# Cross-attention of 64 batches on one core: two batches share a DRAM line and a double slot in SBUF

## The chip, the cores and the metric

The kernel runs on one core of a Trainium2 chip. The metric is the device time of one launch in microseconds (us). Three runs of the kernel before took 360.30, 360.42 and 360.69 us; the median is 360.42.

## The reference

For each of 64 batches, x is 512 x 512 (rows x features) and ctx_1024 is 77 x 512 (keys x features), both float32:

```python
scores  = jnp.einsum('brd,bfd->brf', H_real, H_fake)
weights = jax.nn.softmax(scores, axis=-1)
context = jnp.einsum('brf,bfd->brd', weights, H_fake)
return H_real + context
```

H_real is x, H_fake is ctx_1024. No scale and no mask. The host lays the inputs out before the launch and turns the output back after it.

## The kernel before

One batch is one step of a software pipeline. The host puts x of a batch, transposed, and behind it the transposed context into one DRAM array `xcT` of 128 partition lines: 2048 floats of x and 4 x 77 floats of context, padded to 2368 floats, 9472 bytes a line. The result of a batch is a block of 128 lines of 8192 bytes in `outT`.

SBUF has eight input slots (`xc_sb`) and eight output slots (`out_sb`); batch b uses slot b mod 8. `Batch` holds a batch's slot, parity and round.

SP (the engine of the `sync` block) issues the loads. Batch 0 comes in five parts, batches 1 to 7 in one DMA each; then `reload` waits until the batch that used the slot eight batches ago is added completely (`chunk_added`, four chunks a batch) and issues the next load. At the end SP stores batches 62 and 63 chunk by chunk (`store_by_chunk`, four DMAs of 256 KB each) and waits for all stores. All of this goes over DMA queue q1. ACT issues the stores of batches 0 to 61 over queue q10 (`store`, L345 to L348), two steps behind the scores.

In step t each engine does this, in this order:

- PE: transposes of the context of batch t-1 (L277); the scores of batch t, 64 matmuls (L267), behind a wait for that batch's load; transposes of the probabilities of t-1 (L287); context matmuls of t-2 (L300), one chunk after the other.
- ACT: copies of the transposed probabilities and the context, the exponentials of batch t (L358), and the store of t-2.
- DVE: the maximum of batch t (L416), the low parts of the split operands (L396), the reciprocal (L424) and the four additions of x to the context of t-2 (L391). Before the first addition of a batch it waits until the store from the same output slot, eight batches ago, has landed.
- POOL: after a wait for the load of batch t+1, it normalises the probabilities of t (L224) and copies the context columns of t+1 (L209, L210).

Every engine runs seven steps written out, then seven rounds of an eight-step loop (SP and DVE cut their rounds a little otherwise), then the rest.

Of the kernel before, what the change touches and what calls it, by code (L numbers as in the profile page):

```python
# [35 lines left out]
F32 = mybir.dt.float32  # L36
# [5 lines left out]
P = 128  # L42
UNROLL = 8
Q = 32
H = 64
DMA = 16
WARM = 12
KEYS = 77
TILES = 4
CHUNKS = 4  # L50
LINE = 64


class Batch:


    def __init__(self, i, offset):
        assert offset >= 0
        self.index = i * UNROLL + offset
        self.slot = offset % UNROLL  # L60
        self.parity = offset % 2
        self.round = i + offset // UNROLL
        self.offset = offset


def cross_attention(nc, xcT, outT):
    B, _, W = xcT.shape
    K, T, C = KEYS, TILES, CHUNKS
    R = T * P
    Z = K - Q  # L70
    assert 2 * Q < K < 3 * Q and K + Z <= P and R == C * P
    assert UNROLL % 2 == 0 and C * R * 4 <= 4 * 2048


    PEEL = (B - 1) % UNROLL
# [3 lines left out]
    with ExitStack() as stack:  # L79
        def sbuf(name, shape, dtype=F32):  # L80
            return stack.enter_context(nc.sbuf_tensor(name, shape, dtype))
# [4 lines left out]
        def semaphore(name):  # L86
            return stack.enter_context(nc.semaphore(name))


        xc_sb = [sbuf(f"xc_sb{s}", [P, W]) for s in range(UNROLL)]  # L90
        x_sb = [slot[:, 0:T * R].rearrange("p (t c r) -> p t c r", t=T, c=C) for slot in xc_sb]
        ctxT_sb = [slot[:, T * R:T * R + C * K].rearrange("p (c k) -> p c k", c=C) for slot in xc_sb]

        out_sb = [sbuf(f"out_sb{s}", [P, C * R]) for s in range(UNROLL)]
# [15 lines left out]
        ctx_ps = psum("ctx_ps", [P, 512])  # L110
        context = [psum(f"context{c}", [P, R]) for c in range(C)]

        x_loaded = [semaphore(f"x_loaded{s}") for s in range(UNROLL)]
        first_ctx_loaded = semaphore("first_ctx_loaded")
        first_loaded = [None] + [semaphore(f"first_loaded{t}") for t in range(1, T)]
        stored = [semaphore(f"stored{s}") for s in range(UNROLL)]
# [20 lines left out]
        context_ready = semaphore("context_ready")  # L137
        chunk_added = semaphore("chunk_added")

        def tiles(bank):  # L140
            return bank[:, 0:T * K].rearrange("p (t k) -> p t k", t=T)

# [11 lines left out]

        @block.sync
        def _(sp):
            def load(b):
                if b.offset > 0:
                    sp.dma_start(xc_sb[b.slot][:], xcT[b.index]).then_inc(x_loaded[b.slot], DMA)
                    return  # L160

                sp.dma_start(xc_sb[0][:, T * R:W], xcT[0, :, T * R:W]).then_inc(first_ctx_loaded, DMA)
                for t in range(T):
                    rows = slice(t * R, t * R + R)
                    sp.dma_start(xc_sb[0][:, rows], xcT[0, :, rows]).then_inc(first_loaded[t] if t else x_loaded[0], DMA)

            def store_by_chunk(b):

                for c in range(C):
                    sp.wait_ge(chunk_added, b.index * C + c + 1)  # L170
                    part = slice(c * R, c * R + R)
                    sp.dma_start(outT[b.index, :, part], out_sb[b.slot][:, part]).then_inc(stored[b.slot], DMA)
# [7 lines left out]
            for t in range(UNROLL):  # L180
                load(Batch(0, t))

            rounds = B // UNROLL - 1
            with sp.Fori(0, rounds) as i:
                for u in range(UNROLL):
                    reload(i, UNROLL + u)
            for t in range(UNROLL + rounds * UNROLL, B):
                reload(0, t)

            for t in range(B - 2, B):  # L190
                store_by_chunk(Batch(0, t))

            for s in range(UNROLL):
                by_chunk = s in ((B - 2) % UNROLL, (B - 1) % UNROLL)
                stores = len(range(s, B, UNROLL)) + (C - 1 if by_chunk else 0)
                sp.wait_ge(stored[s], stores * DMA)

        @block.gpsimd
        def _(pool):
            nc.gpsimd.memset(identity[:], 0.0).then_inc(identity_zeroed, 1)  # L200

            pool.wait_ge(identity_zeroed, 1)
            nc.gpsimd.affine_select(out=identity[:], in_=identity[:], compare_op=ALU.not_equal, fill=1.0,
                                    base=0, pattern=[[-1, P]], channel_multiplier=1).then_inc(identity_ready, 1)

            def arrange_ctx(b):

                cols, source = ctx_cols[b.parity], ctxT_sb[b.slot]
                nc.gpsimd.tensor_copy(cols[:, :, 0:K], source[:])  # L209
                nc.gpsimd.tensor_copy(cols[:, :, K:K + Z], source[:, :, Q:K]).then_inc(ctx_cols_ready, 1)  # L210

            def wait_for_sums(b):
                if b.offset >= 2:

                    pool.wait_ge(probs_turned, b.index - 1)

                pool.wait_ge(inv_sum_ready, b.index + 1)

            def normalise(b):

                scale = inv_sum[b.parity][:].unsqueeze(2)
                for cols, keys in ((slice(0, K), slice(0, K)), (slice(K, K + Z), slice(Q, K))):
                    source = exps[b.parity][:, :, keys]
                    last = nc.gpsimd.tensor_tensor(probs[b.parity][:, :, cols], source,  # L224
                                                   scale.to_broadcast(list(source.shape)), ALU.mult)
                last.then_inc(probs_ready, 1)

            def step(i, t):

                b = Batch(i, t + 1)  # L230
                pool.wait_ge(x_loaded[b.slot], b.round * DMA + DMA)
# [12 lines left out]
        @block.tensor  # L244
        def _(pe):
# [9 lines left out]
            def score(b):  # L255
                if b.offset == 0:
                    pe.wait_ge(first_ctx_loaded, DMA)
                pe.wait_ge(x_loaded[b.slot], b.round * DMA + DMA)
                if b.offset >= 2:

                    pe.wait_ge(exps_ready, b.index - 1)
                for t in range(T):
                    if b.offset == 0 and t > 0:
# [56 lines left out]
        def _(act):  # L320
# [56 lines left out]
        def _(dve):  # L377
# [67 lines left out]
            for c in range(2):  # L445
                add(Batch(0, B - 2), c)
# [34 lines left out]
```

## Time and profile before

| what | us |
|---|---|
| median of three runs | 360.42 |
| the profiled execution | 360.58 |
| its span | 358.7 |
| PE busy | 340.2 (95%) |
| DVE busy | 277.4 (77%) |
| ACT busy | 268.1 (75%) |
| POOL busy | 116.9 (33%) |
| DMA queue q1 (loads, last stores) | 53.4% of 16 engines |
| DMA queue q10 (stores) | 43.1% of 16 engines |

The span is the profiled execution from its first to its last instruction or landing; the execution's own time is 1.9 us more. The share of a DMA queue is the time its packets took, of the time of 16 DMA engines. A transfer of 128 lines is 128 data packets, eight on each engine, and 16 small packets that raise its semaphore. PE's clock was granted in full (0.996 in the mean).

### The profile page before, as it was taken

To read this page: it belongs to the slowest core of one execution; us is meant where nothing else is said; L and a number is where in the kernel's file an instruction comes from. 1 tells how busy PE (TensorE), PEld (TensorE's weight loads), DVE (VectorE), ACT (ScalarE), POOL (GpSimd) and SP (SyncE) were. 2 spreads that over 40 slices of the span, in tenths; PEclk is the share of its full clock that TensorE was granted. 3 is DMA by queue.
4 is the path that set the end of the run, shared out by engine and by line. 5 is a ranking of instruction groups with operands and counts; after the bars stand their busy time and mean duration, and the time that the engine had idled before them with its cause. 6 is when DMAs were issued, how large, how long until landed. Compare 5 with 4: busy or idle time off the path is not lost.

```text
span 358.7 us, 13808 instructions
## 1 busy us (share of the span) xinstructions
PE 340.2 (95%) x5132; PEld 294.3 (82%) x5132; DVE 277.4 (77%) x519; ACT 268.1 (75%) x833; POOL 116.9 (33%) x262
## 2 busy tenths in 40 slices
PE   8899999999999999999999999999999999999972
PEld 6788888888888888888888888887888878878851
DVE  1387888878888888888888888778777787787883
ACT  1787787778778877877787788777687787776860
POOL 1432443344234324433442343242332433423310
PEclk9999999999999999999999999999999999999998
DMA  7999999999999999999999999999999999998466
GB/s 249 430 412 426 422 427 422 423 424 425 429 427 425 427 426 425 426 432 426 427 425 425 428 429 426 425 426 428 426 429 425 427 427 424 428 430 348 164 274 214
DMA packets 19888, 144.93 MB, mean 404 GB/s; under 512 B 2208, under 2 KB 2336, under 8 KB 3872
## 3 DMA queue, kind: packets, MB, share of 16 engines
q1 hardware_dynamic: 10944, 79.70, 53.4%
q10 hardware_dynamic: 8928, 65.02, 43.1%
q8 instruction: 10, 0.16, 0.2%
q14 instruction: 6, 0.05, 0.0%
HBM read 77.59 MB, written 67.11 MB: 403 GB/s over the span
## 4 chain that ended last, share of the span: by engine, by line
PE 60%; DMA 30%; DVE 3%; ACT 3%; issue 2%; POOL 0%; DVEq 0%; ACTq 0%; SPq 0%; POOLq 0%
DMA xc_sb<-xcT 30%; PE scores L267 27%; PE context L300 19%; PE pT_ps L287 7%; PE ctx_ps L277 5%; DVE out_sb L391 2%; ACT exps L358 2%; PE context L249 2%; ACT pT L323 1%; DVE pT L396 0%; POOL probs L224 0%; DVE ctx L396 0%; DVEq L79 0%; ACTq L79 0%; DVE inv_sum L424 0%
## 5 line engine op out<-in xcount | busy, mean ns | idle before, releaser
L323 ACT ACTIVATE pT<-pT_ps 96x512 fp32r<-96x512 f32 (+2 forms) x192 | 113.5, 591 | 69.5 <-PE pT_ps L287 67.2
L391 DVE TENSOR_TENSOR out_sb<-context,xc_sb 128x512 f32<-128x512 f32 x256 | 164.3, 684 | 0.5
L267 PE MATMUL scores<-xc_sb 128*64 128x77 f32 x4096 | 152.6, 231 | 6.5 <-DMA xc_sb<-xcT 6.5
L267 PEld LDWEIGHTS scores<-xc_sb 128*64 128x64 f32 x4096 | 142.6, 136 | 19.3 <-DMA xc_sb<-xcT 11.9
L224 POOL TENSOR_TENSOR probs<-exps,inv_sum 128x308 f32<-128x308 f32 (+1 forms) x128 | 73.6, 598 | 226.3 <-DVE inv_sum L424 144.5
L300 PE MATMUL context<-pT,ctx 128*128 128x512 f32 x512 | 134.2, 404 | 0.8 <-issue 0.8
L300 PEld LDWEIGHTS context<-pT,ctx 128*128 128x128 f32 x512 | 91.4, 189 | 17.9 <-issue 1.2
L358 ACT ACTIVATE exps<-scores,neg_max 128x77 f32<-128x77 f32 x256 | 78.3, 317 | 8.1 <-DVE neg_max L416 8.1
L416 DVE TENSOR_REDUCE neg_max<-scores 128x4 f32<-128x308 f32 x64 | 30.6, 479 | 64.8 <-PE scores L267 64.8
L323 ACT ACTIVATE ctx<-ctx_ps 128x512 fp32r<-128x512 f32 (+1 forms) x128 | 75.7, 591 | 2.3
L358 ACT ACTIVATION_READ_ACCUMULATOR exps<-scores,neg_max 128x1 f32 x256 | 51.1, 200 | 0.0
L396 DVE TENSOR_TENSOR pT<-pT_ps,pT 77x512 fp32r<-77x512 f32 x64 | 43.3, 677 | 1.1 <-ACT pT L323 1.0
L287 PE MATMUL pT_ps<-identity,probs 128*128 128x128 f32 x256 | 41.9, 286 | 2.2 <-DVE pT L396 2.1
L396 DVE TENSOR_TENSOR ctx<-ctx_ps,ctx 77x512 fp32r<-77x512 f32 x64 | 43.3, 677 | 0.7 <-ACT ctx L323 0.6
L277 PEld LDWEIGHTS ctx_ps<-identity,ctx_cols 128*128 128x128 f32 x256 | 31.7, 140 | 9.2 <-POOL ctx_cols L210 0.8
L277 PE MATMUL ctx_ps<-identity,ctx_cols 128*128 128x128 f32 x256 | 38.6, 273 | 0.5 <-DVE ctx L396 0.5
L287 PEld LDWEIGHTS pT_ps<-identity,probs 128*128 128x128 f32 x256 | 26.7, 140 | 8.0 <-POOL probs L224 2.7
L209 POOL COPY ctx_cols<-xc_sb 128x308 f32<-128x308 f32 x64 | 28.6, 448 | 1.6 <-DMA xc_sb<-xcT 1.6
L210 POOL COPY ctx_cols<-xc_sb 128x180 f32<-128x180 f32 x64 | 21.9, 342 | 0.0
L424 DVE RECIPROCAL inv_sum<-row_sum 128x4 f32<-128x4 f32 x64 | 11.4, 178 | 7.2 <-ACT exps L358 2.9
L249 PE MATMUL context<-ones 128*128 128x512 f32 x12 | 5.5, 642 | 1.5 <-DVE ones L379 1.5
L249 PEld LDWEIGHTS context<-ones 128*128 128x128 f32 x12 | 3.8, 327 | 2.4 <-DVE ones L379 1.5
(11 smaller groups left out, 3.9 us busy)
## 6 DMA issues: line engine op xcount, KB each, us to landing
xc_sb<-xcT SPq DMA_DIRECT2D x63, 1184.0 KB, 21.4
outT<-out_sb ACTq DMA_DIRECT2D x62, 1024.0 KB, 18.5
outT<-out_sb SPq DMA_DIRECT2D x8, 256.0 KB, 3.0
xc_sb<-xcT SPq DMA_DIRECT2D x4, 256.0 KB, 4.2
xc_sb<-xcT SPq DMA_DIRECT2D x1, 160.0 KB, 2.3
```

Of the source, the lines that this page charges most:

```text
L209: nc.gpsimd.tensor_copy(cols[:, :, 0:K], source[:])
L210: nc.gpsimd.tensor_copy(cols[:, :, K:K + Z], source[:, :, Q:K]).then_inc(ctx_cols_ready, 1)
L224: last = nc.gpsimd.tensor_tensor(probs[b.parity][:, :, cols], source, scale.to_broadcast(list(source.shape)), ALU.mult)
L267: last = nc.tensor.matmul(tiles(scores[b.parity])[h, t, :], x_sb[b.slot][:, t, c, h], ctxT_sb[b.slot][:, c, :], start=(c == 0), stop=(c == ...
L277: last = nc.tensor.transpose(ctx_ps[:, c * P:(c + 1) * P], ctx_cols[b.parity][:, c, :], identity[:])
L287: last = nc.tensor.transpose(pT_ps[:, t * P:(t + 1) * P], probs[b.parity][:, t, :], identity[:])
L300: last = nc.tensor.matmul(context[c][:], ctx[b.parity][n][:, c * P:(c + 1) * P], pT[b.parity][n][:], start=(n == 0), stop=(n == 1))
L323: return nc.scalar.activation(out, in_, ACT.Copy)
L358: last = nc.scalar.activation(exps[s][:, r, :], tiles(scores[s])[:, r, :], ACT.Exp, bias=neg_max[s][:, r:r + 1], accum_out=row_sum[s][:, r ...
L391: nc.vector.tensor_tensor(out, context[c][:].rearrange("p (t r) -> p t r", t=T), x_sb[b.slot][:, :, c, :], ALU.add).then_inc(chunk_added, 1)
L396: return nc.vector.tensor_tensor(out, value, high.bitcast(F32), ALU.subtract)
L416: nc.vector.tensor_reduce(neg_max[b.parity][:], tiles(scores[b.parity]), AX.X, ALU.max, negate=True).then_inc(neg_max_ready, 1)
```

## The change

The host puts two batches beside each other: a line of `xcT` holds x of the even batch, x of the odd batch, then the context of both, 4712 floats used of 4736. `outT` has 32 blocks of 128 lines of 16384 bytes. SBUF has four double input slots and four double output slots of about the same total size.

- Batches 0 to 5 are loaded singly, in 13 DMAs (the context part ahead of x; for batches 2 and 3, and 4 and 5, the context of both in one). Batches 6 and 7, and every later pair, come in one DMA of 128 lines of 18848 bytes.
- A pair is reloaded when the second batch of the pair before it in that slot is added.
- ACT stores in every second step, a whole pair at once, when its second batch is added. The last pair is still stored chunk by chunk by SP.
- PE and POOL wait for a batch's load through `wait_for_load`; DVE waits for the earlier store of a double slot once a pair.

```diff
@@ loads (sync block)
-            def load(b):
-                if b.offset > 0:
-                    sp.dma_start(xc_sb[b.slot][:], xcT[b.index]).then_inc(x_loaded[b.slot], DMA)
-                    return
...
+            def load_singles():
+                sp.dma_start(pair_sb[0][:, CTX[0]], xcT[0, :, CTX[0]]).then_inc(first_ctx_loaded, DMA)
                 for t in range(T):
                     rows = slice(t * R, t * R + R)
...
+                    sp.dma_start(pair_sb[0][:, rows], xcT[0, :, rows]).then_inc(first_loaded[t], DMA)
+                sp.dma_start(pair_sb[0][:, CTX[1]], xcT[0, :, CTX[1]]).then_inc(single_loaded[1], DMA)
+                sp.dma_start(pair_sb[0][:, X[1]], xcT[0, :, X[1]]).then_inc(single_loaded[1], DMA)
+                both = slice(2 * N, USED)
+                for n in range(2, SINGLES, 2):
+                    tile, row = pair_sb[n // 2], xcT[n // 2]
+                    sp.dma_start(tile[:, both], row[:, both]).then_inc(single_loaded[n], DMA)
+                    sp.dma_start(tile[:, X[0]], row[:, X[0]]).then_inc(single_loaded[n], DMA)
+                    sp.dma_start(tile[:, X[1]], row[:, X[1]]).then_inc(single_loaded[n + 1], DMA)
+
+            def load(b):
+                slot = b.slot // 2
+                sp.dma_start(pair_sb[slot][:, 0:USED], xcT[b.pair, :, 0:USED]).then_inc(pair_loaded[slot], DMA)
 
             def reload(i, t):
                 b = Batch(i, t)
 
-                sp.wait_ge(chunk_added, (b.index - UNROLL) * C + C)
+                sp.wait_ge(chunk_added, (b.index + 1 - UNROLL) * C + C)
                 load(b)
@@ store (scalar block)
                 act.wait_ge(chunk_added, b.index * C + C)
-                act.dma_start(outT[b.index], out_sb[b.slot][:]).then_inc(stored[b.slot], DMA)
+                act.dma_start(outT[b.pair], sums_sb[b.slot // 2][:]).then_inc(pair_stored[b.slot // 2], DMA)
...
-                if t >= 2:
+                if t >= 3 and t % 2:
                     store(Batch(i, t - 2))
@@ add (vector block)
-                if b.offset >= UNROLL and c == 0:
-
-                    dve.wait_ge(stored[b.slot], b.round * DMA)
+                if b.offset >= UNROLL and c == 0 and b.slot % 2 == 0:
+
+                    dve.wait_ge(pair_stored[b.slot // 2], b.round * DMA)
```

## Rows read from the trace of the kernel before

**Rows 1.** The page: its head, parts 1, 3 and 4.

```profile
span 358.7 us, 13808 instructions
...
PE 340.2 (95%) x5132; PEld 294.3 (82%) x5132; DVE 277.4 (77%) x519; ACT 268.1 (75%) x833; POOL 116.9 (33%) x262
...
q1 hardware_dynamic: 10944, 79.70, 53.4%
q10 hardware_dynamic: 8928, 65.02, 43.1%
...
PE 60%; DMA 30%; DVE 3%; ACT 3%; issue 2%; POOL 0%; DVEq 0%; ACTq 0%; SPq 0%; POOLq 0%
...
```

**Rows 2.** Timeline of PE: start, us, line, operation, [idle before <-releaser].

```profile
...
46.37 2.38 PE L267 MATMUL scores<-xc_sb 128*64 128x77 f32 x64
...
202.17 2.38 PE L267 MATMUL scores<-xc_sb 128*64 128x77 f32 x64
...
207.36 2.38 PE L267 MATMUL scores<-xc_sb 128*64 128x77 f32 x64
...
228.47 2.38 PE L267 MATMUL scores<-xc_sb 128*64 128x77 f32 x64 [0.26 <-DMA xc_sb<-xcT]
...
306.07 2.38 PE L267 MATMUL scores<-xc_sb 128*64 128x77 f32 x64 [0.33 <-DMA xc_sb<-xcT]
...
339.33 2.38 PE L267 MATMUL scores<-xc_sb 128*64 128x77 f32 x64 [0.26 <-DMA xc_sb<-xcT]
...
```

**Rows 3.** DMA from 240 to 280 us: queues (packets, MB, share), issues (landing).

```profile
...
DMA packets 2185, 17.10 MB, mean 427 GB/s; under 512 B 250, under 2 KB 250, under 8 KB 250
...
q1 hardware_dynamic: 1096, 9.21, 54.4%
q10 hardware_dynamic: 1089, 7.89, 46.8%
...
xc_sb<-xcT SPq DMA_DIRECT2D x8, 1184.0 KB, 26.8
outT<-out_sb ACTq DMA_DIRECT2D x8, 1024.0 KB, 23.4
```

**Rows 4.** DMA queue q1 in the windows 328:330, 330:334 and 334:339.

```profile
...
q1 hardware_dynamic: 5, 0.04, 4.8%
...
q1 hardware_dynamic: 6, 0.05, 2.9%
...
DMA  0010010200109499393993939909499020010010
...
q1 hardware_dynamic: 8, 0.07, 3.3%
...
```

**Rows 5.** DMA after 356 us, and SP's last issue with its landing.

```profile
...
DMA packets 26, 0.05 MB, mean 17 GB/s; under 512 B 3, under 2 KB 3, under 8 KB 26
...
q1 hardware_dynamic: 26, 0.05, 4.5%
...
353.07 0.33 SPq L172 DMA_DIRECT2D outT<-out_sb  x1
...
outT<-out_sb SPq DMA_DIRECT2D x1, 256.0 KB, 5.2
```

**Rows 6.** First two store issues (ACT); DMA queue q1 until 25 us.

```profile
...
21.46 0.43 ACTq L348 DMA_DIRECT2D outT<-out_sb  x1
...
26.63 0.34 ACTq L348 DMA_DIRECT2D outT<-out_sb  x1
...
q1 hardware_dynamic: 1634, 8.98, 92.7%
...
```

**Rows 7.** Store issues on ACT near the end.

```profile
...
334.65 0.34 ACTq L348 DMA_DIRECT2D outT<-out_sb  x1
...
345.56 0.35 ACTq L348 DMA_DIRECT2D outT<-out_sb  x1
```

**Rows 8.** DMA from 40 to 80 us: the instruction queue.

```profile
...
q8 instruction: 5, 0.08, 0.7%
...
```

More of the change, by code:

```diff
@@ L51 @@
 LINE = 64
+SINGLES = 6
 class Batch:
@@ L63, in __init__ @@
         self.offset = offset
+        self.pair = i * (UNROLL // 2) + offset // 2
 def cross_attention(nc, xcT, outT):
-    B, _, W = xcT.shape
+    B, W = 2 * xcT.shape[0], xcT.shape[2]
     K, T, C = KEYS, TILES, CHUNKS
     R = T * P
+    N = T * R
+    USED = 2 * (N + C * K)
     Z = K - Q
     assert 2 * Q < K < 3 * Q and K + Z <= P and R == C * P
-    assert UNROLL % 2 == 0 and C * R * 4 <= 4 * 2048
+    assert UNROLL == 8 and USED <= W and C * R * 4 <= 4 * 2048
     PEEL = (B - 1) % UNROLL
@@ L87, in semaphore @@
             return stack.enter_context(nc.semaphore(name))
[L90 to L94, printed above, removed]
+        pair_sb = [sbuf(f"pair_sb{s}", [P, W]) for s in range(UNROLL // 2)]
+        X = [slice(n * N, n * N + N) for n in range(2)]
+        CTX = [slice(2 * N + n * C * K, 2 * N + n * C * K + C * K) for n in range(2)]
+        x_sb = [pair_sb[s // 2][:, X[s % 2]].rearrange("p (t c r) -> p t c r", t=T, c=C) for s in range(UNROLL)]
+        ctxT_sb = [pair_sb[s // 2][:, CTX[s % 2]].rearrange("p (c k) -> p c k", c=C) for s in range(UNROLL)]
+        sums_sb = [sbuf(f"sums_sb{s}", [P, 2 * N]) for s in range(UNROLL // 2)]
+        out_sb = [sums_sb[s // 2][:, X[s % 2]] for s in range(UNROLL)]
         identity = sbuf("identity", [P, P])
@@ L138, in cross_attention, with wait_for_load @@
         chunk_added = semaphore("chunk_added")
+        def wait_for_load(engine, b):
+            if 0 < b.offset < SINGLES:
+                engine.wait_ge(single_loaded[b.offset], DMA if b.offset > 2 and b.offset % 2 else 2 * DMA)
+            elif b.offset >= SINGLES:
+                rounds = b.round if b.slot < SINGLES else b.round + 1
+                engine.wait_ge(pair_loaded[b.slot // 2], rounds * DMA)
         def tiles(bank):
@@ L156, in _ @@
         def _(sp):
-            def load(b):
-                if b.offset > 0:
-                    sp.dma_start(xc_sb[b.slot][:], xcT[b.index]).then_inc(x_loaded[b.slot], DMA)
-                    return
-                sp.dma_start(xc_sb[0][:, T * R:W], xcT[0, :, T * R:W]).then_inc(first_ctx_loaded, DMA)
+            def load_singles():
+                sp.dma_start(pair_sb[0][:, CTX[0]], xcT[0, :, CTX[0]]).then_inc(first_ctx_loaded, DMA)
                 for t in range(T):
                     rows = slice(t * R, t * R + R)
[L165 to L172, printed above, removed]
+                    sp.dma_start(pair_sb[0][:, rows], xcT[0, :, rows]).then_inc(first_loaded[t], DMA)
[10 more added lines that the diff above has]
+                sp.dma_start(pair_sb[slot][:, 0:USED], xcT[b.pair, :, 0:USED]).then_inc(pair_loaded[slot], DMA)
             def reload(i, t):
                 b = Batch(i, t)
-                sp.wait_ge(chunk_added, (b.index - UNROLL) * C + C)
+                sp.wait_ge(chunk_added, (b.index + 1 - UNROLL) * C + C)
                 load(b)
-            for t in range(UNROLL):
+            load_singles()
+            for t in range(SINGLES, UNROLL, 2):
                 load(Batch(0, t))
@@ L184, in _ @@
             with sp.Fori(0, rounds) as i:
-                for u in range(UNROLL):
+                for u in range(0, UNROLL, 2):
                     reload(i, UNROLL + u)
-            for t in range(UNROLL + rounds * UNROLL, B):
+            for t in range(UNROLL + rounds * UNROLL, B, 2):
                 reload(0, t)
             for t in range(B - 2, B):
[L191 to L196, printed above, removed]
+                b = Batch(0, t)
+                for c in range(C):
+                    part = slice(t % 2 * N + c * R, t % 2 * N + c * R + R)
+                    sp.wait_ge(chunk_added, b.index * C + c + 1)
+                    sp.dma_start(outT[b.pair, :, part], sums_sb[b.slot // 2][:, part]).then_inc(
+                        pair_stored[b.slot // 2], DMA)
+            for s in range(UNROLL // 2):
+                last = s == (B - 1) % UNROLL // 2
+                sp.wait_ge(pair_stored[s], (len(range(2 * s, B, UNROLL)) + (2 * C - 1 if last else 0)) * DMA)
         @block.gpsimd
@@ L230, in step @@
                 b = Batch(i, t + 1)
-                pool.wait_ge(x_loaded[b.slot], b.round * DMA + DMA)
+                wait_for_load(pool, b)
                 if t >= 1:
@@ L257, in score @@
                     pe.wait_ge(first_ctx_loaded, DMA)
-                pe.wait_ge(x_loaded[b.slot], b.round * DMA + DMA)
+                wait_for_load(pe, b)
                 if b.offset >= 2:
@@ L262, in score @@
                 for t in range(T):
-                    if b.offset == 0 and t > 0:
+                    if b.offset == 0:
                         pe.wait_ge(first_loaded[t], DMA)
@@ L479 @@
     outT = result.results[0]["outT"]
-    return np.ascontiguousarray(outT.reshape(B, P, C, T, P).transpose(0, 3, 4, 2, 1)).reshape(B, R, D)
+    return np.ascontiguousarray(outT.reshape(B // 2, P, 2, C, T, P).transpose(0, 2, 4, 5, 3, 1)).reshape(B, R, D)
```

21 lines of the change are left out of this document (12 added, 9 removed).

## The prediction

> **What bounds the kernel now.** I read the shares first. TensorE is busy for 95% of the span and the two large DMA queues together fill 96.5% of the 16 DMA engines [rows 1], so the shares name two candidates and the order in time has to decide. The starts of the scores on PE decide it [rows 2]: batch 8 starts at 46.37, and one batch follows the other in 5.19 us (202.17 to 207.36, batches 38 and 39) with no idle before it; the reader sees the first "[... <-DMA]" of the steady part at batch 43, 228.47. From there the pitch is 5.55 us (306.07, batch 57, to 339.33, batch 63, in six steps) and each start waits for a load. There are 21 such starts, and 21 x 0.35 = 7.4 us is all that the loads cost TensorE. But the DMA stream is not slower in the second half than in the first: 40 us of steady work move about 1090 packets of each queue, and with 128 lines and 16 completion packets to a transfer that is 7.6 transfers of each kind, one pair in 5.28 us, at 427 GB/s [rows 3]. TensorE lives on a lead of loaded batches until it is used up.
>
> Why 5.55 and not 5.28? The last load shows it [rows 4]. By 328 us queue q1 is nearly empty, yet 5, 6 and 8 of its packets follow in the next three windows, the last 8 between 334 and 339. Eight lines are one engine's share of a load (128/16), and the last scores start at 339.33. So one DMA engine runs some 11 us behind the others at the end, and a load has landed only when that engine's eight lines have. The end of the kernel says the same [rows 5]: after 356 us only 26 packets are left, one after the other, which is a single engine. This slowest engine is never empty from about 2 us to 358 us. Its work, 5.55 us for each load plus store, sets the time; the chain of waits names it as DMA with 30% [rows 1].
>
> **The change, part by part.** (1) *Fewer, longer packets.* Two loads become one of 18848-byte lines, two stores one of 16384-byte lines. What does a packet cost beside its bytes? A 2048-byte packet alone on an engine: 4.5% of 16 x 2.7 us over 26 packets, 3 of them small, gives 84 ns [rows 5]. An 8192-byte one: 46.8% of 16 x 40 us over 1089 packets, of which 963 carry data (7.89 MB), gives 309 ns, and a 9472-byte one likewise 356 ns [rows 3]. The line through 84 and 309 has 36.6 ns for 1000 bytes and 9 ns at zero, which I also take for a completion packet. The shares of the two queues sum to 101.2%: packets overlap by about 3 ns, so a packet saved is worth 6 ns. A pair of loads: 96 bytes less on a line (3.5 ns) and one packet less (6 ns) make 9.6 ns, x 8 lines on an engine = 77 ns, and one completion packet less, 6 ns: 83 ns. A pair of stores: 8 x 6 + 6 = 53 ns. Ahead of the last load stand 29 pair loads and 28 pair stores: 29 x 0.083 + 28 x 0.053 = 3.9 us less. The bounds: nothing, if long lines are cut up again, and 57 x 8 x 0.009 + 57 x 0.009 + 0.8 (bytes) = 5.4 us without overlap. What makes the slow engine slow (0.27 us in each 5.55) I take to go with time or bytes, so that it stays; if it goes with packets, some 5 us more go (rival A).
>
> The Trainium skill, "DMA: Bandwidth & Descriptors", section "Why small descriptors are slow (HBM only)", puts the fixed cost at about 3 cycles a packet and calls joining descriptors worth it only at 256 bytes and below. By that, lines of 9472 bytes have 3 cycles in 299, 1% or 3.6 ns, and the sum would be about 1.6 us of packets, 0.3 of completions and 0.8 of bytes, 2.7 us instead of 3.9: by the sums below just no gain. The trace's intercept of 9 ns speaks for somewhat more.
>
> (2) *Stores begin one step later.* The first store was issued at 21.46 and the queue q10 moved nothing before 25.0; by then q1 had brought 8.98 MB, 7.4 loads [rows 6]. From then on both queues take turns packet by packet (1096 to 1089 [rows 3]), so this lead stays. After the change the first pair store is issued where the second was, at 26.63, and the eight first loads are through by then on most engines (8.98 MB at 25.0, 9.7 MB in all). The lead becomes 8.0. So 0.6 store of work (8 x 0.309 + 0.13 = 2.6 us each on the slow engine) moves from before the last load to after it: 1.6 us. Against it stands a gap of 0 to 0.8 us at 27 us, until the reload of slot 0, which now also comes with batch 1; I take 0.3.
>
> (3) *Coarser reloads.* A pair's load is issued after its second batch is added and is needed six steps after its first, so it has 5 steps less the chain, about 21 us in the slow stage where a pair takes 10.97. The queue of the slow engine never runs dry, and nothing is lost. The same holds for the output: pair stores have about 34 us until their slot is written again, against 23 us of landing time [rows 3].
>
> (4) *The last pair.* Batch 62 used to start when its own load was there and 63 one load later. Now both land together: the scores of 62 start at 339.3 - 3.9 - 1.6 + 0.3 = 334.1, and 63 follows at TensorE's own pitch, 334.1 + 5.19 = 339.3. That is the old start. The whole gain is spent here: the last batch cannot hide behind a pair landing.
>
> (5) *The tail.* Before, the slow engine carried a backlog of stores to the end: the last chunk is issued at 353.07 and lands 5.2 us later, at 358.3 [rows 5], 18.95 us after the last scores, and the page's span ends 0.4 later. After, stores 60 and 61 go as one transfer, issued where store 61 is issued now, 6.23 us after the last scores (345.56 against 339.33) [rows 7]. The slow engine's older stores (56 to 59, 4 x 2.6 us from 334.1) end at 344.5, so it is idle until that transfer. Its packets start 0.85 us after the issue, as in the idle stretch where the issue is at 334.65 [rows 7] and the digits of DMA, an eighth of a us each from 334 on, rise at the 12th and 13th [rows 4]. Then it has 8 x 0.609 us, eight chunk stores of 8 x 0.084 us, 0.3 for its slowness and 0.4 to the landing: 4.9 + 5.4 + 0.7 = 11.0. But 2048-byte packets follow each other in 80 ns, 0.3 us less: 10.7. End: 339.3 + 6.23 + 0.85 + 10.7 = 357.1, against 358.3 now.
>
> (6) *Start and waits.* Batches 0 to 5 come singly in a few more, smaller DMAs: 24 packets more on an engine, 0.15 us, paid by the padding that is no longer read. Two more issues of 0.43 us on SP hide behind a queue that is 20 us deep. Fewer issues on SP and ACT save nothing on the path. PE's and POOL's waits only change their semaphore.
>
> Sum: the last landing 1.2 us earlier; since the gap at 27 us and the turn-taking are soft, I take 1.0. The profiled execution took 360.58 us for a span of 358.7 [rows 1], and lies 0.16 above the median of 360.42. 360.58 - 1.0 = **359.6 us**. This kernel's measurement tells about 0.2% (0.7 us) from no change, so this is a gain just at its edge.
>
> **Rivals.**
> A: *The slow engine's extra time goes with packets.* It is 5.55 - 5.28 = 0.27 us in 16 data packets, 17 ns each; halved, it gives 0.13 us a batch, over the 41 batches that a lag of 11 us stands for (11/0.27) 5.3 us. For it: no row splits the two. Against it: 8192-byte and 9472-byte packets alike are on the normal line in the mean, and an engine that is disturbed from outside loses time, not packets. The last pair then lands at 334.1 - 5.3 = 328.8, the last scores start at 334.0 (TensorE alone would allow 46.37 + 55 x 5.19 = 331.8), and with the tail as it is now, 18.95, the end is at 352.9: 355.2 us. The Trainium skill, same page, "Latency and other measured facts", guesses that a slower engine suffers from its descriptor rings' port; this kernel issues no DMA from POOL, to which that guess is tied.
> B (slower): *Merging saves too little for what the pair costs at the end.* The price is fixed, 5.19 us at step (4); the pay is the saving of (1) and (2). If long lines are cut into pieces again, (1) is zero: last scores 339.3 - 1.6 + 0.3 + 5.19 = 343.2, end 343.2 + 17.8 = 361.0, 2.7 later than now: 363.3 us. It decides where (1) saves less than 2.7 us, 0.095 us for a pair of batches; from there to 2.0 us the time stays within 0.7 us of the old one.
> C: *Long packets move slower.* The 16384-byte packets of the instruction queue do: 0.7% of 16 x 40 us over 5 packets is 0.90 us, where the line above gives 0.61 [rows 8]. If data lines did too, a pair would take 8 x (0.90 + 1.04) = 15.5 us instead of 10.97, 29 times 4.5: about 490 us. Against it: they are another kind of transfer with another destination, and from 2048 over 8192 to 9472 bytes the data packets lie on one line.
>
> **Chances.** Forecast 0.62 (its own range 358.2 to 361.0: 0.36 faster, 0.22 same, 0.04 slower). A 0.12 (0.10 faster, 0.02 same). B 0.16 (0.05 same, 0.11 slower). C 0.03. Something unnamed 0.07 (0.02, 0.02, 0.03). Together 0.48 faster, 0.31 same, 0.21 slower. The range takes in the forecast and most of B: 356.5 to 363.0; A's middle, B's far end and C stay out.
>
> **What would show it.** (1) fewer packets, q1 near 7,200 (50 transfers x 144) and q10 near 4,460 (31 x 144), and about 5.21 us for a load and store in steady stretches. (2) q10's first packets after 27 us. (4) every second start of the scores waits for DMA, with pitches of 5.19 and about 5.75, and the last two lie 5.19 apart, the last near 339. (5) an idle stretch of DMA just before 346 us and then full work to 357. Wrong would be: pitches of 5.19 throughout (A), packet counts near the old ones (B), GB/s well under 420 in steady work (C).

## The result, and the profile after

Four runs of the changed kernel took 362.77 to 363.13 us, median 362.89, against 360.56 for the kernel before, run beside it (360.3 to 360.75): ratio 1.0065, 95% interval 1.005 to 1.008. The change makes the kernel 2.3 us slower. The forecast of 359.6 us has the wrong sign. The time lies just inside the upper end of the stated range, which was there for rival B; B had said 363.3.

The page of the changed kernel, its head and parts 1, 3 and 4:

```profile
span 361.3 us, 13560 instructions
...
PE 338.4 (94%) x5132; PEld 293.7 (81%) x5132; DVE 277.2 (77%) x519; ACT 268.2 (74%) x833; POOL 117.1 (32%) x262
...
q1 hardware_dynamic: 7200, 79.30, 53.9%
q10 hardware_dynamic: 4464, 65.01, 42.5%
...
PE 51%; DMA 37%; ACT 4%; DVE 3%; issue 2%; SPq 1%; ACTq 0%; DVEq 0%
```

Beside [rows 1] the engines are as busy as they were and the bytes are the same; only the packets are fewer (7200 for 10944, 4464 for 8928), and the chain names DMA with 37% where it had 30%. So the compute side can be left alone.

The starts of the scores on PE (start, us, line, operation, [idle before <-releaser]):

```profile
155.14 2.38 PE L290 MATMUL scores<-pair_sb 128*64 128x77 f32 x64
160.63 2.38 PE L290 MATMUL scores<-pair_sb 128*64 128x77 f32 x64 [0.25 <-DMA pair_sb<-xcT]
...
326.11 2.38 PE L290 MATMUL scores<-pair_sb 128*64 128x77 f32 x64 [0.61 <-DMA pair_sb<-xcT]
331.28 2.38 PE L290 MATMUL scores<-pair_sb 128*64 128x77 f32 x64
337.14 2.38 PE L290 MATMUL scores<-pair_sb 128*64 128x77 f32 x64 [0.63 <-DMA pair_sb<-xcT]
342.34 2.38 PE L290 MATMUL scores<-pair_sb 128*64 128x77 f32 x64
```

After the start, the first wait for a load comes at batch 30 (160.63); before it came at batch 43 [rows 2]. From then on only every second start waits, since a pair lands at once, and 16 pairs (batches 30 to 62) take 337.14 - 160.63 = 176.51 us, 11.03 a pair. The last pair lands for 337.14, which is 2.2 us earlier than the old last load (339.33), but its second batch starts 5.20 later: the last scores are 3.0 us later than before. That is the loss; what follows them is 0.4 us shorter than before (361.3 - 342.34 = 19.0 for 358.7 - 339.33 = 19.4).

The same kernel's DMA: first 26 to 28 us (us; busy time of PE, PEld, DVE, ACT and POOL; granted clock; busy share of the DMA engines; GB/s), then the windows 25:32, 32:40, 80:140 (with its q1), 240:280 (with both queues) and 344:349.5. The DMA line is the last window in 40 slices; a packet counts wholly in the slice where it starts.

```profile
26.00:28.00 2.00, 2.00 (x61) 1.91 (x58) 1.25 (x3) 1.67 (x3) 1.47 (x4) 1.00 0.56 209
...
DMA packets 142, 2.22 MB, mean 318 GB/s; under 512 B 16, under 2 KB 16, under 8 KB 16
...
DMA packets 222, 3.42 MB, mean 427 GB/s; under 512 B 29, under 2 KB 29, under 8 KB 29
...
DMA packets 1656, 25.78 MB, mean 430 GB/s; under 512 B 192, under 2 KB 192, under 8 KB 192
...
q1 hardware_dynamic: 826, 13.76, 53.6%
...
DMA packets 1040, 16.12 MB, mean 403 GB/s; under 512 B 126, under 2 KB 126, under 8 KB 126
...
q1 hardware_dynamic: 527, 8.75, 56.8%
q10 hardware_dynamic: 513, 7.37, 43.3%
...
DMA  3400020000200020000200000000000000000009
...
DMA packets 18, 0.26 MB, mean 48 GB/s; under 512 B 2, under 2 KB 2, under 8 KB 2
```

And of the kernel before in the first four of these windows:

```profile
26.00:28.00 2.00, 2.00 (x61) 1.91 (x56) 1.19 (x2) 1.61 (x3) 1.41 (x4) 1.00 1.03 434
...
DMA packets 366, 2.94 MB, mean 420 GB/s; under 512 B 34, under 2 KB 34, under 8 KB 34
...
DMA packets 432, 3.41 MB, mean 426 GB/s; under 512 B 46, under 2 KB 46, under 8 KB 46
...
DMA packets 3260, 25.60 MB, mean 427 GB/s; under 512 B 360, under 2 KB 360, under 8 KB 360
```

Four readings. Merging does pay a little in undisturbed work: 430 for 427 GB/s from 80 to 140 us, 0.7%. A hole stands at 26 to 28 us, where slot 0 isn't reloaded yet and the first pair store isn't issued: the engines are busy for 56% of it, and 0.72 MB less is moved from 25 to 32 us; from 32 to 40 us nothing is missing any more. And a hole stands at the end: after 344 us one engine works off old stores, a packet at a time. The last of them starts at 346.7 and takes some 0.6 us, and from 347.3 to 349.4 nothing moves at all, until the last pair store comes. Last, from 240 to 280 us, where TensorE waits for every pair, the 16 engines together move 403 GB/s for 427 before. A pair of loads and stores (4.5 MB) in 11.03 us is 409 GB/s: all engines now go at about the pace of the slowest, where they used to run ahead of it. If the slowest engine sets the time, as in the prediction, this costs nothing of its own.

### The profile page after: what moved, and what is told of

Read it like the earlier page. It is cut to its first block, busy times and chain, and to the rows that moved or that the text cites. A ratio compares the mean times of both kernels' runs of the same rounds, so it can differ in the third digit from the quotient of the medians.

```text
span 361.3 us, 13560 instructions
## 1 busy us (share of the span) xinstructions
PE 338.4 (94%) x5132; PEld 293.7 (81%) x5132; DVE 277.2 (77%) x519; ACT 268.2 (74%) x833; POOL 117.1 (32%) x262
## 3 DMA queue, kind: packets, MB, share of 16 engines
q10 hardware_dynamic: 4464, 65.01, 42.5%
## 4 chain that ended last, share of the span: by engine, by line
PE 51%; DMA 37%; ACT 4%; DVE 3%; issue 2%; SPq 1%; ACTq 0%; DVEq 0%
DMA pair_sb<-xcT 37%; PE scores L290 24%; PE context L323 16%; PE pT_ps L310 7%; PE ctx_ps L300 4%; ACT exps L381 3%; DVE sums_sb L414 2%; ACT pT L346 1%; DVE pT L419 1%; SPq L178 0%; ACTq L83 0%; DVEq L83 0%; DVE inv_sum L447 0%; SPq L190 0%; SPq L179 0%
## 5 line engine op out<-in xcount | busy, mean ns | idle before, releaser
L414 DVE TENSOR_TENSOR sums_sb<-context,pair_sb 128x512 f32<-128x512 f32 x256 | 164.2, 684 | 0.9
L290 PE MATMUL scores<-pair_sb 128*64 128x77 f32 x4096 | 152.2, 231 | 11.3 <-DMA pair_sb<-xcT 11.3
L290 PEld LDWEIGHTS scores<-pair_sb 128*64 128x64 f32 x4096 | 142.2, 136 | 23.6 <-DMA pair_sb<-xcT 15.6
L419 DVE TENSOR_TENSOR ctx<-ctx_ps,ctx 77x512 fp32r<-77x512 f32 x64 | 43.3, 677 | 0.7 <-ACT ctx L346 0.6
L310 PEld LDWEIGHTS pT_ps<-identity,probs 128*128 128x128 f32 x256 | 26.8, 140 | 7.7 <-POOL probs L247 1.9
L232 POOL COPY ctx_cols<-pair_sb 128x308 f32<-128x308 f32 x64 | 28.6, 447 | 1.6 <-DMA pair_sb<-xcT 1.6
L233 POOL COPY ctx_cols<-pair_sb 128x180 f32<-128x180 f32 x64 | 21.8, 340 | 0.0
L447 DVE RECIPROCAL inv_sum<-row_sum 128x4 f32<-128x4 f32 x64 | 11.4, 178 | 6.8 <-ACT exps L381 2.7
```

The lines of the kernel that those rows point to most:

```text
L310: last = nc.tensor.transpose(pT_ps[:, t * P:(t + 1) * P], probs[b.parity][:, t, :], identity[:])
L419: return nc.vector.tensor_tensor(out, value, high.bitcast(F32), ALU.subtract)
```

## The experiments

My theory at the start of them: the last pair (a fixed 5.19 us) and the two holes are what the change costs. The rivals: long packets save less than the sum had, or the merged DMAs change how the two queues share the engines. Each median stands with that of the kernel before, run beside it.

**The last pair loaded in two DMAs (e1_last_single).** Changed kernel; context moved between the two x of a line, batch 63's x in a DMA of its own:

```diff
+            sp.dma_start(pair_sb[3][:, 0:E], xcT[last.pair, :, 0:E]).then_inc(pair_loaded[3], DMA)
+            sp.dma_start(pair_sb[3][:, E:USED], xcT[last.pair, :, E:USED]).then_inc(last_loaded, DMA)
```

> The changed kernel with the line laid out as x of the even batch, both contexts, x of the odd batch, and the last pair (62, 63) loaded in two DMAs: first x of 62 with both contexts, then x of 63. Theory (the pair's landing is the price): the slowest DMA engine still brings the last byte at 337.1 us, but the scores of 62 start before it and those of 63 right after it, at 337.2 instead of 342.3; that engine then has no idle stretch ahead of the last pair store and all its remaining stores end near 358.3: 360.4 us, 2.5 less than the changed kernel. Rival (the price is in the stream of longer packets, not in the landing): the last scores stay at or above 341, about 362.5 us.

Measured: 362.89 against 360.40, ratio 1.0077 (1.0055 to 1.0099), no gain. Its last scores, and the landing of its last two loads (issues in 304.5 to 315.3):

```profile
335.90 2.38 PE L298 MATMUL scores<-pair_sb 128*64 128x77 f32 x64
342.01 1.20 PE L298 MATMUL scores<-pair_sb 128*64 128x77 f32 x29 [0.85 <-issue]
...
pair_sb<-xcT SPq DMA_DIRECT2D x1, 1332.0 KB, 19.2
pair_sb<-xcT SPq DMA_DIRECT2D x1, 1024.0 KB, 26.7
```

The first half lands earlier, as meant, but the second lands 7.9 us after it (issued 0.4 later, landing 26.7 against 19.2), so batch 63 starts at 342.0, where it did. 8 x 8192 bytes would take 2.5 us on an engine (8 x 0.309); with one 16384-byte store packet of about 0.61 us between each two of them it is 7.4. Expected were 360.4 us and last scores at 337.2, so the theory failed here. The miss points to the rival with the shares: a load that is cut into more packets waits for more packets of the other queue.

**The last pair store on time (e2_tail_store).** Changed kernel; store 60 is issued by SP when its batch is added, 61 alone by ACT:

```diff
+            sp.wait_ge(chunk_added, (B - 4) * C + C)
+            sp.dma_start(outT[B // 2 - 2, :, 0:N], sums_sb[2][:, 0:N]).then_inc(pair_stored[2], DMA)
```

> The changed kernel, with the store of batches 60 and 61 taken apart: SP stores 60 as soon as it is added, ACT stores 61 where it stored both. Theory (the slowest engine's idle time at the end is lost): that engine is idle from 347.8 to 349.5 us in the changed kernel, the scores stay as they are (last at 342.3), and the end moves forward by that 1.7 us: 361.2 us. Rival (the tail after the last scores is set by the adds and the chunk stores alone): 362.9 us, no change.

Measured: 360.49 against 360.40, ratio 1.0009 (0.9994 to 1.0024): 2.4 us of the changed kernel's loss come back. The last scores are at 341.84, 0.5 earlier, so some 1.9 us of it lie behind them. (The 0.5 is no work of the edit: batch 60 already starts at 325.61 for 326.11, ahead of everything that the edit touches.) Expected were 1.7 us. DMA from 344 to 349.5:

```profile
DMA packets 166, 1.25 MB, mean 228 GB/s; under 512 B 17, under 2 KB 17, under 8 KB 17
```

1.25 MB for 0.26: the hole at the end is filled. What follows the last scores shrinks from 19.0 to 16.7 us. This cost is shown, at 1.9 to 2.4 us, and it is of the size of the stretch from 347.3 to 349.4 in which nothing moved.

**The start in halves (e3_early).** Changed kernel; the first reload and the first store go batch by batch:

```diff
+            sp.wait_ge(chunk_added, C)
+            sp.dma_start(pair_sb[0][:, 0:E], xcT[UNROLL // 2, :, 0:E]).then_inc(pair_loaded[0], DMA)
```

> The changed kernel with the layout of e1 and the first reload and the first store taken apart: the first half of slot 0 is reloaded after batch 0, the second after batch 1, and batches 0 and 1 are stored singly. Theory (the queues run dry at 25 to 30 us and this is never regained by the engine that sets the end): 1.0 to 1.6 us back, q10 moves data before 26 us: about 361.6 us. Rival (the gap only takes from the lead that TensorE has): 362.9 us.

Measured: 362.59 (six runs, 360.69 to 363.96) against 360.40, ratio 1.0055 (1.0024 to 1.0085). Expected were 361.6; the 0.3 us to the changed kernel are less than the scatter of these runs. Its DMA in 25:32 and 32:40:

```profile
DMA packets 310, 2.92 MB, mean 417 GB/s; under 512 B 32, under 2 KB 32, under 8 KB 32
...
DMA  9989699699999699799999994399914360299969
...
DMA packets 350, 2.96 MB, mean 370 GB/s; under 512 B 48, under 2 KB 48, under 8 KB 48
```

The first hole is gone, but the next pair's reload and store, both issued at 36.40, make another at about 37 to 39 us: 2.96 MB from 32 to 40 us, where the changed kernel moves 3.42. Over the first 40 us the kernel before moves 15.36 MB, the changed one 14.70, this one 14.99. So the hole was moved more than filled.

The last scores, at 341.67, are 0.67 earlier than the changed kernel's, but the start in halves is not shown to be the reason. Here is batch 60 in e1, e2 and this run (the changed kernel: 326.11):

```profile
325.54 2.38 PE L298 MATMUL scores<-pair_sb 128*64 128x77 f32 x64 [0.59 <-DMA pair_sb<-xcT]
...
325.61 2.38 PE L293 MATMUL scores<-pair_sb 128*64 128x77 f32 x64 [0.62 <-DMA pair_sb<-xcT]
...
325.48 2.38 PE L299 MATMUL scores<-pair_sb 128*64 128x77 f32 x64 [0.60 <-DMA pair_sb<-xcT]
```

e1 and e2 leave the reload and the store at the start as they are, and are as early. What the hole at the start costs stays unmeasured.

**Each load in two DMAs (e4_split_loads).** Kernel before; packets of 4736 bytes against stores of 8192:

```diff
-                    sp.dma_start(xc_sb[b.slot][:], xcT[b.index]).then_inc(x_loaded[b.slot], DMA)
+                    sp.dma_start(xc_sb[b.slot][:, 0:W // 2], xcT[b.index, :, 0:W // 2]).then_inc(x_loaded[b.slot], DMA)
+                    sp.dma_start(xc_sb[b.slot][:, W // 2:W], xcT[b.index, :, W // 2:W]).then_inc(x_loaded[b.slot], DMA)
```

> The kernel before with each of the loads of batches 1 to 63 cut into two DMAs of half the columns: packets of 4736 bytes instead of 9472, twice as many. Theory (a packet costs about 6 ns beside its bytes, and the slow engine's extra goes with time): 8 x 6 + 6 = 54 ns a batch, 3.4 us over 63 batches, 364.0 us. Rival A of the prediction (the slow engine's extra goes with packets, 17 ns each): another 8 x 17 ns over some 45 batches, 6 us more, 370 us. Rival (a packet costs nothing that counts): 360.6 us, and then merging could never have gained anything.

Measured: 370.28 against 360.40, ratio 1.0277 (1.0255 to 1.03), last scores at 351.25. Expected were 364.0 us by packets at 6 ns, and 370 us, the time that came, by rival A. The rest beyond 3.4 us I read as lost turns: until 80 us its loads have brought 20.50 MB for 21.42, its stores 11.31 for 10.70. The pitch decides against rival A. Two starts of the scores that are five batches apart, both behind a load:

```profile
278.41 2.38 PE L268 MATMUL scores<-xc_sb 128*64 128x77 f32 x64 [1.02 <-DMA xc_sb<-xcT]
...
306.54 2.38 PE L268 MATMUL scores<-xc_sb 128*64 128x77 f32 x64 [1.03 <-DMA xc_sb<-xcT]
```

That is 5.63 us a batch, 0.08 more than before. Nine packets more at 6 ns would add 0.05; with rival A's 17 ns on top it would be 0.19. What is lost is the lead: after the start the first wait for a load comes at batch 20 (109.86) and not at batch 43. To see the shares by themselves, the two halves of the change had to be run apart.

**Only the stores paired (e5_stores_paired).** Kernel before; packets of 9472 against 16384 bytes:

```diff
-                act.dma_start(outT[b.index], out_sb[b.slot][:]).then_inc(stored[b.slot], DMA)
+                act.dma_start(outT[b.pair], sums_sb[b.slot // 2][:]).then_inc(pair_stored[b.slot // 2], DMA)
...
-                if t >= 2:
+                if t >= 3 and t % 2:
```

> The kernel before with only the stores in pairs (16384-byte packets on q10), the loads single as before (9472 bytes on q1). Theory (an engine takes the two queues' packets in turns, so the queue with the longer packets gets more of it): stores run ahead as far as they are issued, the lead of loads over stores falls from 7.4 to between 4 and 5, each batch of it puts 2.6 us of stores ahead of the last load: last scores near 346, end 16.3 us later, about 364.5 us. Rival (time goes by bytes alone, whichever queue): last scores near 339 and 360 to 361 us.

**Only the loads paired (e6_loads_paired, run again as e10_loads_paired_again).** Changed kernel; stores batch by batch into halves of the line, packets of 18848 against 8192 bytes:

```diff
-                act.dma_start(outT[b.pair], sums_sb[b.slot // 2][:]).then_inc(pair_stored[b.slot // 2], DMA)
+                half = X[b.slot % 2]
+                act.dma_start(outT[b.pair, :, half], sums_sb[b.slot // 2][:, half]).then_inc(stored[b.slot], DMA)
...
-                if t >= 3 and t % 2:
+                if t >= 2:
```

> The changed kernel with only the loads in pairs (18848-byte packets on q1), each batch stored singly (8192 bytes on q10) as in the kernel before. Theory (turn-taking by packets): loads run ahead of the stores, TensorE hardly waits and its last scores start between 331.8 and 335, but the slowest engine's whole work, less the load packets saved (about 1.3 us), still sets the end near 357: 359.3 us. Rival (pairs of loads cost by their landing, whatever the stores are): last scores near 342, 361 to 363 us.

> The kernel of e6 (loads in pairs, single stores) once more, in more rounds. Both theories: 356 to 357 us, 1.0 to 1.4% under the kernel before. Its last scores start at 331.5 unless an early load is late again (in the profiled execution of e6, batch 1 waited 2.5 us).

Measured: stores paired 364.66 against 360.74, ratio 1.0115 (1.0094 to 1.0136). Loads paired 356.38 against 360.74, ratio 0.9877 (0.9861 to 0.9894), and again 356.78 against 360.58, ratio 0.9908 (0.9884 to 0.9933). Both signs are as expected. With the stores paired the time is too (364.5 expected), the last scores are at 343.92 and not near 346; with the loads paired the gain is 3 us larger than expected (359.3). The four kernels make a table:

| us | stores of 8192 bytes | stores of 16384 bytes |
|---|---|---|
| loads of 9472 bytes | 360.5 | 364.7 |
| loads of 18848 bytes | 356.6 | 362.9 |

DMA from 240 to 280 us with the stores paired (queues, then issues with their landing), and its last scores:

```profile
q1 hardware_dynamic: 1074, 9.11, 57.4%
q10 hardware_dynamic: 502, 7.34, 43.2%
...
xc_sb<-xcT SPq DMA_DIRECT2D x8, 1184.0 KB, 25.6
outT<-sums_sb ACTq DMA_DIRECT2D x4, 2048.0 KB, 12.0
...
343.92 2.38 PE L271 MATMUL scores<-xc_sb 128*64 128x77 f32 x64
```

And with the loads paired, in the second run, with its last scores:

```profile
q1 hardware_dynamic: 549, 9.14, 54.6%
q10 hardware_dynamic: 1055, 7.71, 46.1%
...
pair_sb<-xcT SPq DMA_DIRECT2D x4, 2356.0 KB, 14.1
outT<-sums_sb ACTq DMA_DIRECT2D x7, 1024.0 KB, 36.0
...
331.43 2.38 PE L289 MATMUL scores<-pair_sb 128*64 128x77 f32 x64
```

Before, both queues hold a backlog and land in 26.8 and 23.4 us [rows 3]. Lengthen the loads, and they land in 14.1 while the stores wait 36.0. Lengthen the stores, and they land in 12.0; what the loads lose to them shows best while TensorE still lives on its lead: from 80 to 140 us loads land in 21.5 us (before: 18.5) and stores in 12.3 (before: 15.0). With paired loads TensorE waits for a load once, at the start (1.0 us; 2.5 in the first run), and then never: the last scores are at 331.43, what its own pitch allows (331.8 in the prediction). Until 240 us its stores have moved 40.86 MB for 42.40 before, its loads 58.66 for 57.97. The stores are done after the scores, where they cost less. This version beats both kernels.

**Waits on SP (e7_sp_waits).** Kernel before; a test of whether SP's instructions and their fetching cost loads anything:

```diff
+                for _ in range(64):
+                    sp.wait_ge(first_ctx_loaded, DMA)
```

> The kernel before with 64 waits that are fulfilled already behind each reload on SP, which has 5 us to spare in each step; nothing else changes. Theory (the slow engine is slowed by the fetching of instructions, of which there are about 216 a step in the trace): its extra 0.27 us a step grows by about 64/216, 0.08 us over 45 steps, 3.5 us: 364 us. Rival (its slowness has nothing to do with instructions): 360.4 us.

Measured: 363.71 against 360.74, ratio 1.0088 (1.0072 to 1.0105). The time is the expected one, the reason isn't: the pitch while loads are awaited is 5.56 on average (218.59 to 340.98 in 22 steps; before: 5.54) where the theory had 5.63. The first wait comes at 218.59 for 228.47, the last scores at 340.98, 1.65 later, and about 1 us more lies behind them. I don't know by what. It says that SP's instructions aren't free, and nothing on the change's 2.3 us, for which it has fewer.

**Each pair store in two DMAs (e8_store_halves).** Changed kernel; the grain of the stores stays a pair, the packets are 8192 bytes again:

```diff
-                act.dma_start(outT[b.pair], sums_sb[b.slot // 2][:]).then_inc(pair_stored[b.slot // 2], DMA)
+                for half in X:
+                    act.dma_start(outT[b.pair, :, half], sums_sb[b.slot // 2][:, half]).then_inc(
+                        pair_stored[b.slot // 2], DMA)
```

> The changed kernel, where ACT issues each pair store at the same place as two DMAs of half the line (8192-byte packets) one behind the other. Theory (turn-taking by packets decides when the last load lands, not the step at which stores are issued): loads take 18848 bytes to the stores' 8192, TensorE hardly waits, last scores between 331.8 and 335, the slowest engine's whole work sets the end: 357 us, within 1 us of the kernel with single stores (356.4). Rival (the coarse issue of stores in every second step makes the loss): last scores near 342, 362.9 us.

Measured: 358.82 against 360.58, ratio 0.9948 (0.9926 to 0.9971): 4.1 us less than the changed kernel, with the stores cut in two at the same bytes, slots and steps of issue. So the coarse issue of the stores is not what makes the loss. Expected were 357 us; the last scores are at 337.68 and not at 332 to 335 (in the profiled execution, which at 360.04 us is the slowest of five). The stores now come so late that DVE waits for them (line waited for: us, times, longest):

```profile
DVE sums_sb L416 <- DMA outT<-sums_sb: 9.3, 8, 1.3
```

**Each store in two DMAs (e9_before_store_halves).** Kernel before; packets of 9472 against 4096 bytes:

```diff
-                act.dma_start(outT[b.index], out_sb[b.slot][:]).then_inc(stored[b.slot], DMA)
+                for half in (slice(0, 2 * R), slice(2 * R, 4 * R)):
+                    act.dma_start(outT[b.index, :, half], out_sb[b.slot][:, half]).then_inc(stored[b.slot], DMA)
```

> The kernel before with each of ACT's stores issued as two DMAs of half the columns: packets of 4096 bytes on q10 against 9472 on q1. Theory (turn-taking sets which queue is served first, the slowest engine's whole work sets the end): last scores 331.8 to 335 instead of 339.3, and yet 62 stores x (8 x 6 + 6) ns = 3.3 us more work: 363 to 364 us. Rival (the last load's landing sets the time): 7 us earlier, 354 us.

Measured: 362.76 against 360.58, ratio 1.0087 (1.0049 to 1.0126). The loads go ahead as the theory has it (until 80 us 22.71 MB for 21.42) and PE waits for one load only, but the last scores are at 344.52. The issues on ACT say why (line, engine: duration ns min/median/max, first and last start; then one issue; then PE's longest wait: us, times, longest):

```profile
L349 ACTq DMA_DIRECT2D outT<-out_sb x124: 338/367/4554, 21.7 to 351.1; - x124
...
257.90 3.28 ACTq L349 DMA_DIRECT2D outT<-out_sb  x1
...
PE pT_ps L287 <- DVE pT L397: 12.6, 6, 3.4
```

Issuing a store held ACT for up to 4.55 us, and the softmax behind it was late: PE's waits of 12.6 us are nearly all of the 12.7 by which the last scores lie behind 331.8. Why some issues take so long isn't shown. It isn't the backlog alone: in e10 the stores lie further behind (36.0 us to landing) and none of 62 issues takes more than 0.39 us. All twelve issues over 0.6 us here are the second of two stores issued one right behind the other, and so are all of e8's, up to 3.27 us. A new wait took the place of the old one.

**Each pair load in two DMAs (e11_load_halves).** The fast version, e6, with its load packets halved to 9424 bytes:

```diff
-                sp.dma_start(pair_sb[slot][:, 0:USED], xcT[b.pair, :, 0:USED]).then_inc(pair_loaded[slot], DMA)
+                for half in (slice(0, USED // 2), slice(USED // 2, USED)):
+                    sp.dma_start(pair_sb[slot][:, half], xcT[b.pair, :, half]).then_inc(pair_loaded[slot], DMA)
```

> The kernel of e6 and e10 (loads in pairs, single stores), where each pair load is issued at the same place as two DMAs of half the line one behind the other: packets of 9424 bytes on q1 against 8192 on q10, as in the kernel before. Theory (the gain of e6 came from the loads' larger share of the turns): TensorE waits for loads again, last scores near 341, and the time goes back to 361 to 362.5 us. Rival (the gain came from the load packets saved): twice the load packets cost their own price alone, 29 x 8 x 6 ns and the completions, 1.5 us: 358 to 358.5 us, and last scores still near 332.

Measured: 363.52 against 360.41, ratio 1.0078 (1.0054 to 1.0102), last scores at 344.95. Its DMA from 240 to 280 us, its longest wait on PE, and the first and last of the 20 starts that wait for a pair behind the start of the kernel:

```profile
q1 hardware_dynamic: 1006, 8.43, 54.2%
q10 hardware_dynamic: 1070, 7.85, 46.5%
...
pair_sb<-xcT SPq DMA_DIRECT2D x8, 1178.0 KB, 16.3
...
PE scores L290 <- DMA pair_sb<-xcT: 13.2, 21, 1.1
...
130.29 2.38 PE L290 MATMUL scores<-pair_sb 128*64 128x77 f32 x64 [0.64 <-DMA pair_sb<-xcT]
...
339.76 2.38 PE L290 MATMUL scores<-pair_sb 128*64 128x77 f32 x64 [0.56 <-DMA pair_sb<-xcT]
```

The same slots, bytes and reloads, 6.9 us apart by the length of the load packets alone (363.52 against 356.6). Packets at 6 ns explain 29 x 8 x 0.006 = 1.4 us of it. With the old lengths of packets the loads come as they used to: the last lands for 339.76, before it was 339.33, and batch 63 follows 5.19 later. By the time alone this run, like e4, would leave room for rival A. But its pairs come 11.02 us apart (209.47 us for 19), and those of the changed kernel, with half as many packets, 11.03; rival A has 0.27 between the two. And the stores speak against it: in e5 fewer store packets cost 3.9 us, in e8 more of them gained 4.1 us, and in e9 twice as many cost 2.2 us, all of it behind an issue that held ACT, where rival A has 62 x 8 x 23 ns = 11.4 us. Of the explanations named here only the shares give these signs.

## Why the prediction was wrong

(1) *Fewer, longer packets.* The counts are exact, 7200 and 4464. The saving was put at 83 + 53 ns a pair, and this is the step that failed most. In the stretch that waits for loads a pair takes 11.03 us where two batches took 11.09 (20 steps from 228.47 to 339.33): 0.06 us saved and not 0.14. The rate in steady work agrees, with 0.7% of 10.56 us, 0.07. Over 29 pairs 0.06 us makes 1.7 us where the sum has 3.9. Even of this, 0.03 us a pair is the padding that is no longer read (96 bytes a line by the prediction's own line), and e11, with packets of half the length, has a pitch of 11.02: what a packet costs beside its bytes can't be seen there. e4, with packets of 4736 bytes, has 0.08 us for nine more of them, some 9 ns each. Why cutting below 9472 bytes costs that and joining above it saves next to nothing stays open. The 6 ns were the difference of two larger figures, and the line through only two sizes.

The packets of 16384 bytes took 0.61 us, as the line had them (43.3% of 640 us over 450 data packets in 240:280, from the 7.37 MB of q10), and a load's of 18848 took the 0.70 of the line (53.6% of 960 us over 730 data packets in 80:140), so rival C is out.

(2) *Stores begin one step later.* The lead of 8.0 loads was right (9.03 MB of loads by 25 us and 0.57 MB more by 27, and no store yet). The gap, set at 0.3 us, was too small: from 26 to 28 us the engines are busy for 0.56, which is 0.9 us in the mean, and the kernel has moved 0.66 MB less by 40 us (15.36 against 14.70), 1.5 us at 427 GB/s. I had looked at the reload of slot 0 alone; the first pair store comes late too.

Together: the last pair lands 3.0 us later than forecast (337.14 against 334.1). Of this 2.2 is step (1), 3.9 less 1.7, if the early pairs saved as much as the late ones; the 0.8 that is left is about what the gap is beyond its 0.3. That the slowest engine lost as much in the gap as the mean of 16 isn't shown, and e3, which was to show what the gap costs, did not.

(3) *Coarser reloads cost nothing.* Beside the hole of step (2) nothing else shows: from 32 to 40 us as much is moved as before, and e11's pairs, reloaded as coarsely, end at 339.76 for 339.33.

(4) *The last pair.* Right, and the reason why so small a miss turned the sign: the two batches start 5.20 apart (5.19 forecast), and the whole saving had to pay for it. So rival B is what came: merging saves too little for what the pair costs at the end. It said that it decides where step (1) saves less than 2.7 us, 0.095 us a pair, and 1.7 and 0.06 are less. Its last scores, 343.2, were put for no saving at all, and 342.34 were measured. Only the reason it gave for this far end, long lines cut up again, is not what happened: the packets are counted as long as they were asked for.

(5) *The tail.* Span less last scores is 18.96 us, forecast 17.8 + 0.4 = 18.2. The idle stretch is where I put it, and the pair store comes 6.2 us after the last scores as forecast (issued at 348.56). The term is 0.8 us short, and where in it isn't known. e2 shows that filling the hole saves 1.9 to 2.4 us.

(6) *Start and waits* cost nothing that the rows show: batch 8 starts at 46.35, before at 46.37.

What I missed beside the steps is the finding of the runs. The prediction itself said that the queues take turns packet by packet, and used this for the lead only. It read the turns from [rows 3], 1096 packets of q1 to 1089 of q10, and these counts don't show them: one load and one store a batch, of 144 packets each, give equal counts in whatever order they go. What shows the turns are e1's 7.9 us between the two halves of a pair, and the four kernels with e8 and e11. The packets of the kernel before agree: strung together by their times from 40 to 80 us, each starting where another ended, about five in six data packets follow one of the other queue. If a turn is a packet, then the length of a packet is a queue's share. The change lengthens both by the same factor (18848 to 16384 is 1.15, 9472 to 8192 is 1.16), so the shares stay and only its costs are left; either half alone shifts the ratio by two, and is worth -4 or +4 us. The Trainium skill, "DMA: Bandwidth & Descriptors", section "Queues, rings and completion order", says that each engine goes round the queues that have work for it, a whole packet at a time. The trace agrees, with a line of a transfer as the packet: e1's second half took 7.9 us for eight lines that need 2.5 alone. Nothing in this case shows what makes one of the 16 engines slow (5.55 us a step against 5.28), and it stays open, as does the part of e6's gain that goes beyond what was expected of it.

## What to carry to other kernels

Where two DMA queues share the engines and both hold a backlog, compare the lengths of their packets before anything else: the queue that the critical engine waits for should have the longer ones, and its transfers shouldn't be cut. Merging transfers also makes their grain coarser: count what waits for the first and the last piece, since that is paid at the start and at the end, while the saving was 0.06 us in 11.09 here. And when a forecast gain is spent again at a fixed price (here 5.2 us at the last pair), its sign hangs on every small term, so the chances must be near even.

## What the runs showed of the hardware that I had not expected

- The share by packet length: from 240 to 280 us loads land in 26.8 us beside stores of like length, in 14.1 when their packets are doubled, and stores in 12.0 for 23.4 when theirs are.
- Issuing a DMA isn't of fixed cost: 0.37 us in the median on ACT in e9, but up to 4.55 us. The long ones, in e8 and e9, are all the second of two issued back to back; with single stores, 36.0 us behind, none took over 0.39 us (e10).
- The time of a packet hardly depends on the other queue: 9472 bytes took 0.36 us beside stores of 8192 bytes and, from 80 to 140 us of e5, beside 16384 (53.5% of 960 us over 1431 data packets). Where TensorE waits for the loads the mean of load packets is longer (0.78 for 0.70 us in the changed kernel, 56.8% of 640 us over 464; 0.38 for 0.36 in e5), through a part of them: half still take the 0.70 and 0.36. What the long ones wait for the rows don't tell.
- 64 waits that are already fulfilled on SP, ahead of nothing but the next reload, made the kernel 0.9% slower; the pace hardly changed, and the cause is open.
